# New orders of the instructions on all engines of an eight-core recurrent attention kernel

**Profile.** The page is one execution under the profiler, slowest core; times in us unless marked ns, Lnnn a source line. Parts: engine busy times, 40 slices in busy tenths (PEclk is TensorE's granted clock), DMA queues, the critical chain, the costliest instruction groups (busy, mean ns, idle before and its releaser), DMA issues.

```text
span 509.4 us, 22642 instructions; the slowest of 8 cores (507.2 to 509.4 us)
## 1 busy us (share of the span) xinstructions
PE 489.9 (96%) x9365; PEld 353.4 (69%) x9370; DVE 407.0 (80%) x732; ACT 349.0 (69%) x669; POOL 324.4 (64%) x361
## 2 busy tenths in 40 slices
PE   7889998899999999999999998999999999999997
PEld 3467674466677678767776777677777777678763
DVE  3755358888899889988899898898988998889443
ACT  2345444676687887878787778677877787787743
POOL 3013225787777769786788667787686977667420
PEclk9999999999999999999999999999999999999999
DMA  7700000116102211132321214210343002310100
GB/s 219 232 3 2 3 1 2 32 45 220 42 4 86 86 43 55 36 127 62 89 65 44 90 60 110 86 44 19 111 129 86 23 24 76 88 43 12 38 3 21
DMA packets 14901, 32.58 MB, mean 64 GB/s; under 512 B 2256, under 2 KB 3664, under 8 KB 14544
## 3 DMA queue, kind: packets, MB, share of 16 engines
q1 hardware_dynamic: 14800, 31.13, 20.6%
HBM read 19.07 MB, written 0.26 MB: 38 GB/s over the span
## 4 chain that ended last, share of the span: by engine, by line
PE 81%; DVE 7%; issue 4%; ACT 3%; POOL 1%; POOLq 0%; DVEq 0%; ACTq 0%
PE front L1026 24%; PE so L1094 8%; PE tp L1103 8%; PE tq L1038 8%; PE so L1062 6%; PE front L1126 5%; PE so L914 4%; PE tp L1076 4%; PE front L1134 4%; DVE rots L718 2%; PE so L1055 2%; PE front L876 1%; ACT vbuf L506 1%; PE tp L930 1%; PE front L862 1%
## 5 line engine op out<-in xcount | busy, mean ns | idle before, releaser
L1026 PE MATMUL front<-wattn,x 128*128 128x512 f32 x288 | 146.2, 602 | 2.2 <-DVE rots L718 1.5
L432 POOL TENSOR_TENSOR rots<-rots,rn 128x512 f32<-128x512 f32 x96 | 99.1, 1043 | 53.8 <-DVE rn L742 50.0
L424 POOL TENSOR_TENSOR rots<-rots 128x512 f32<-128x512 f32 x96 | 120.7, 1275 | 3.8 <-DVE rots L718 3.8
L718 DVE TENSOR_TENSOR rots<-front,ltable 128x1024 f32<-128x1024 f32 x96 | 114.9, 1217 | 0.5 <-POOL rots L424 0.2
L444 POOL TENSOR_TENSOR p<-p,rinv 128x512 f32<-128x512 f32 x48 | 50.0, 1043 | 43.7 <-DVE rinv L774 43.7
L559 ACT ACTIVATE sq<-front 128x512 f32<-128x512 f32 x96 | 57.2, 596 | 20.8 <-PE front L1026 20.6
L1094 PEld LDWEIGHTS so<-pT,vbuf 64*64 64x64 f32 x3072 | 49.3, 134 | 22.5 <-ACT pT L592 20.4
L454 ACT ACT_TABLE_LOAD x47 | 60.3, 1283 | 1.6 <-PEq L1220 0.8
L1038 PE MATMUL tq<-ident,rots 128*128 128x128 f32 x384 | 59.1, 276 | 0.0
L726 DVE TENSOR_REDUCE n<-sq 128x16 f32<-128x1024 f32 x48 | 58.3, 1215 | 0.4
L1026 PEld LDWEIGHTS front<-wattn,x 128*128 128x128 f32 x288 | 44.8, 190 | 16.3 <-issue 15.1
(11 more groups left out here) (141 smaller groups left out, 824.7 us busy)
## 6 DMA issues: line engine op xcount, KB each, us to landing
vbuf<-vbuf SPq DMA_DIRECT2D x48, 192.0 KB, 2.4
wattn<-in_wattn SPq DMA_DIRECT2D x20, 256.0 KB, 3.5
wattn<-in_wattn SPq DMA_DIRECT2D x2, 1664.0 KB, 11.6
wffn<-in_wffn SPq DMA_DIRECT2D x6, 537.5 KB, 6.3
wattn<-in_wattn SPq DMA_DIRECT2D x6, 512.0 KB, 5.3
vbuf<-vbuf SPq DMA_DIRECT2D x36, 64.0 KB, 2.2
wattn<-in_wattn SPq DMA_DIRECT2D x4, 384.0 KB, 3.7
vbuf<-in_mask SPq DMA_DIRECT2D x1, 864.0 KB, 7.8
```

Of the source, the lines that this page charges most:

```text
L424: nc.gpsimd.tensor_tensor(own, own, other, ALU.add).then_inc(added, 1)
L432: nc.gpsimd.tensor_tensor(r3, r3, rn[:, n % 2, at:at + H // 2].unsqueeze(2).broadcast_to([128, H // 2, DH]), ALU.mult).then_inc(normed, 1)
L718: nc.vector.tensor_tensor(rots[:, qk::2, part].rearrange("p k (h d) -> p k h d", d=DH), src.unsqueeze(1).broadcast_to([128, 2, H // 2, DH] ...
L1026: mm(pj[:, i % 2, :], x[:, 128 * t:128 * t + 128], wattn[:, l % 2, 512 * i:512 * i + 512], start=True, stop=True).then_inc(proj_ready, 1)
```

**Old kernel.**

| | before |
|---|---|
| median of 3 runs | 512.45 us |
| the profiled execution's own time | 511.15 us |
| its span, slowest core | 509.4 us |
| TensorE (PE) busy | 489.9 us, 96% |
| VectorE (DVE) busy | 407.0 us, 80% |
| ScalarE (ACT) busy | 349.0 us, 69% |
| GpSimd (POOL) busy | 324.4 us, 64% |
| TensorE's granted clock, mean | 0.999 |

**Task.**

```python
xn = layernorm(x)                                  # (8, 512, 128), one of the 8 per core
s = causal_attention(xn, 16 heads of 8) @ Wo + bo  # the gate branch
y = xn
for i in range(6):                                 # the recurrent branch
    a = shift_tokens(y)                            # half of the features one token later
    q, k, v = split(a @ Wqkv[i])                   # 16 heads of 64
    q, k = rotary(l2norm(q) * q_scale[i]), rotary(l2norm(k) * k_scale[i])
    y = local_attention(q, k, v, window=32) @ Wo[i] + y
    h = layernorm_affine(shift_tokens(y)) @ W1[i] + b1[i]
    y = (h[:, :341] * gelu(h[:, 341:])) @ W2[i] + b2[i] + y
out = x + s * silu(y)
```

**Change tried.** All tables of numbers are set anew, for all five engines. Beside them `MOVED` gives each engine an own shift of each piece of a job, one set for jobs 0 to 2 and one for each of jobs 20, 21, 22 and 23. The sum of both is sorted as before. `g_low` and `g_high` of a light unit now both raise `f_scored`, and the maxima wait for two counts a unit, so that either may come first. No instruction that computes is added or taken away. Of the table the diff below shows the ends of VectorE's and TensorE's lists; of the shifts it shows VectorE's sets for jobs 20, 21, 22 and 23 and TensorE's for job 23, with the beginnings of those for jobs 20 and 21, in this order.

```diff
@@ -34,74 +34,246 @@
 TIMES = {
...
     "dve": [
...
-        ("norms", 0, -73.042), ("proj", 3, -71.519), ("norms", 1, -70.838), ("norms", 2, -68.302),
-        ("norms", 3, -67.608), ("g_query", 14, -67.477), ("g_max", 15, -67.176), ("g_query", 15, -65.878),
-        ("score", 0, -51.537), ("g_norm", 3, -46.738), ("sum", 0, -45.503), ("score", 1, -45.245),
-        ("sum", 1, -44.603), ("wo", 0, -28.032), ("var", 0, -26.485), ("wide", 0, -20.638),
-        ("up", 0, -9.633), ("down", 0, -8.420),
...
+        ("score", 0, -33.076), ("g_norm", 3, -30.227), ("sum", 0, -28.897), ("score", 1, -27.775),
+        ("sum", 1, -26.046), ("wo", 0, -10.925), ("var", 0, -9.032), ("wide", 0, -4.036),
+        ("up", 0, 7.102), ("down", 0, 8.443),
     ],
     "pe": [
...
-        ("g_turn", 14, 255.054), ("proj", 4, 256.142), ("g_shift", 28, 259.833), ("g_value", 13, 261.223),
-        ("turn", 0, 261.562), ("proj", 5, 261.590), ("g_turn", 15, 262.732), ("turn", 1, 263.438),
-        ("g_shift", 29, 265.518), ("g_shift", 30, 266.225), ("turn", 2, 267.409), ("g_shift", 31, 268.228),
-        ("g_value", 14, 268.953), ("turn", 3, 269.239), ("g_value", 15, 270.027), ("score", 0, 272.563),
-        ("g_tile", 3, 274.641), ("score", 1, 274.646), ("g_norm", 3, 277.086), ("turnp", 0, 281.237),
-        ("pv", 0, 282.944), ("turnp", 1, 284.118), ("pv", 1, 287.045), ("g_wo", 0, 287.966),
-        ("wo", 0, 291.558), ("mean", 0, 297.562), ("wide", 0, 301.196), ("up", 0, 306.622),
-        ("down", 0, 313.392),
...
+        ("score", 1, 321.777), ("g_tile", 3, 322.326), ("g_norm", 3, 323.670), ("turnp", 0, 328.215),
+        ("pv", 0, 330.224), ("turnp", 1, 331.980), ("pv", 1, 334.087), ("g_wo", 0, 336.533),
+        ("wo", 0, 338.393), ("mean", 0, 342.721), ("wide", 0, 347.535), ("up", 0, 353.556),
+        ("down", 0, 360.501),
     ],
 }
+ZONES = [[0, 3], [20, 21], [21, 22], [22, 23], [23, 24]]
+MOVED = {
...
+    "dve": [
+        {
...
+        {
+            ("down", 0): 14.399, ("norms", 0): -1.925, ("norms", 1): 0.339, ("norms", 2): 1.552,
+            ("norms", 3): 2.026, ("proj", 0): 0.372, ("proj", 1): 2.004, ("proj", 2): -0.761,
+            ("proj", 3): 0.597, ("score", 0): -0.743, ("score", 1): 0.001, ("squares", 0): -0.797,
+            ("squares", 1): -1.942, ("sum", 0): -0.307, ("sum", 1): 0.620, ("up", 0): 0.462,
+            ("var", 0): 1.016, ("wide", 0): 0.860, ("wo", 0): -0.347,
+        },
+        {
+            ("down", 0): 6.173, ("norms", 0): -1.922, ("norms", 1): -0.993, ("norms", 2): -0.649,
+            ("norms", 3): -1.405, ("proj", 0): -0.500, ("proj", 1): 0.042, ("proj", 2): -2.045,
+            ("proj", 3): -0.557, ("score", 0): 1.683, ("score", 1): 1.126, ("squares", 0): -2.518,
+            ("squares", 1): -2.810, ("sum", 0): 0.378, ("sum", 1): -0.273, ("up", 0): -0.592,
+            ("var", 0): 4.530, ("wide", 0): 2.827, ("wo", 0): -0.269,
+        },
+        {
+            ("down", 0): 21.644, ("norms", 0): 0.282, ("norms", 1): 0.237, ("norms", 2): 1.840,
+            ("norms", 3): 0.875, ("proj", 0): -0.460, ("proj", 1): -0.102, ("proj", 2): -0.590,
+            ("proj", 3): 0.375, ("score", 0): 2.793, ("score", 1): 1.751, ("squares", 0): -1.076,
+            ("squares", 1): -0.343, ("sum", 0): 1.696, ("sum", 1): 1.836, ("up", 0): 3.385,
+            ("var", 0): 5.027, ("wide", 0): 5.922, ("wo", 0): 0.025,
+        },
+        {
+            ("down", 0): 54.983, ("norms", 0): 1.761, ("norms", 1): 1.240, ("norms", 2): 1.547,
+            ("norms", 3): 1.177, ("proj", 0): -1.423, ("proj", 1): -1.104, ("proj", 2): -0.685,
+            ("proj", 3): 1.809, ("score", 0): 1.168, ("score", 1): 1.574, ("squares", 0): -1.402,
+            ("squares", 1): -1.670, ("sum", 0): -0.886, ("sum", 1): 3.673, ("up", 0): 29.664,
+            ("var", 0): 33.061, ("wide", 0): 34.243, ("wo", 0): 9.683,
+        },
+    ],
+    "pe": [
...
+        {
+            ("down", 0): 3.648, ("mean", 0): 0.745, ("proj", 0): -0.124, ("proj", 1): 0.343,
+            ("proj", 2): -0.627, ("proj", 3): 0.178, ("proj", 4): -1.071, ("proj", 5): -2.858,
+            ("pv", 0): 0.977, ("pv", 1): 0.321, ("score", 0): 0.981, ("score", 1): 0.987,
...
+        {
+            ("down", 0): -0.668, ("mean", 0): 1.436, ("proj", 0): -0.221, ("proj", 1): -0.131,
+            ("proj", 2): -1.280, ("proj", 3): -0.106, ("proj", 4): 1.235, ("proj", 5): -0.027,
...
+        {
+            ("down", 0): 41.698, ("mean", 0): 15.214, ("proj", 0): 1.610, ("proj", 1): 0.556,
+            ("proj", 2): 0.378, ("proj", 3): 1.374, ("proj", 4): 1.985, ("proj", 5): -1.429,
+            ("pv", 0): -2.304, ("pv", 1): -1.187, ("score", 0): 1.387, ("score", 1): -0.439,
+            ("turn", 0): -0.697, ("turn", 1): -1.149, ("turn", 2): 0.877, ("turn", 3): 2.329,
+            ("turnp", 0): -3.761, ("turnp", 1): -3.075, ("up", 0): 45.680, ("wide", 0): 20.080,
+            ("wo", 0): 8.785,
+        },
+    ],
+}
 
 
 def plan(engine):
 
-    parts = [(PERIOD * n + at, kind, n, i) for kind, i, at in TIMES[engine]
-             for n in range(1 if kind.startswith("g_") else NJOBS)]
+    def moved(kind, n, i):
+        return sum(table.get((kind, i), 0.0) for (first, end), table in zip(ZONES, MOVED[engine]) if first <= n < end)
+
+    parts = [(round(PERIOD * n + at + moved(kind, n, i), 3), kind, n, i) for kind, i, at in TIMES[engine] if not kind.startswith("g_")
+             for n in range(NJOBS)]
+    parts += [(at, kind, 0, i) for kind, i, at in TIMES[engine] if kind.startswith("g_")]
     return [part[1:] for part in sorted(parts)]
 
 
@@ -677,7 +849,7 @@
             def maxima(u):
                 t, j = F_UNITS[u]
                 nk = 128 * (t + 1)
-                dve.wait_ge(f_scored, u + 1)
+                dve.wait_ge(f_scored, u + 1 if u < ALONE else ALONE + 2 * (u - ALONE + 1))
                 dve.wait_ge(f_max_turned, past(u - 1))
                 if u < ALONE:
                     nc.vector.reduce_max(most1[:, u % 2, :].rearrange("p (g c) -> p g c", c=32)[:, :, CH],
@@ -879,8 +1051,7 @@
                     for r, rows in enumerate(ROWS):
                         done = mm(fb[:, r, 256 * a + nk - 128:256 * a + nk], causal_h[rows, 0, part, :], causal_h[rows, 1, part, :],
                                   start=False, stop=(part == 1))
-                if a:
-                    done.then_inc(f_scored, 1)
+                done.then_inc(f_scored, 1)
```

More of the change, by code:

```diff
@@ L36 @@
         ("shift", 0, -38.500), ("shift", 1, -36.984), ("load", 0, -36.000), ("load", 1, -28.000),
-        ("g_load", 0, -4.640), ("wo", 0, 60.127), ("down", 0, 89.943),
+        ("g_load", 0, -4.640), ("wo", 0, 63.390), ("down", 0, 89.935),
     ],
     "pool": [
-        ("g_keep", 16, -137.949), ("g_keep", 17, -131.527), ("g_keep", 18, -131.371), ("g_keep", 19, -122.172),
-        ("g_keep", 20, -115.502), ("g_keep", 21, -109.939), ("g_keep", 22, -108.723), ("g_keep", 23, -82.011),
-        ("g_keep", 24, -69.454), ("tables", 0, -64.239), ("add", 0, -49.896), ("add", 1, -46.168),
@@ L43 @@
[L43 to L47, removed]
+        ("g_keep", 16, -124.197), ("g_keep", 17, -119.445), ("g_keep", 18, -94.374), ("g_keep", 19, -70.532),
@@ new lines @@
+        ("g_keep", 20, -60.520), ("g_keep", 21, -57.651), ("g_keep", 22, -39.288), ("g_keep", 23, -31.236),
+        ("g_keep", 24, -29.000), ("tables", 0, -26.008), ("add", 0, -11.020), ("add", 1, -7.933),
+        ("g_keep", 25, -7.594), ("g_keep", 26, -7.571), ("add", 2, -7.500), ("scale", 0, -1.937),
+        ("g_keep", 27, -1.482), ("scale", 1, -0.984), ("add", 3, 1.829), ("tail", 0, 1.975),
+        ("scale", 2, 2.434), ("g_keep", 28, 3.957), ("scale", 3, 6.283), ("g_keep", 29, 7.713),
+        ("g_keep", 30, 8.007), ("g_keep", 31, 9.424), ("sum", 0, 18.260), ("sum", 1, 21.988),
@@ L48 @@
+        ("rstd", 0, 37.409),
     ],
     "act": [
[L50 to L54, removed]
@@ L61 @@
-        ("pv", 1, 63.466), ("g_sa", 0, 68.991), ("mean", 0, 70.580), ("up", 0, 86.674),
+        ("g_out", 7, -172.283), ("g_exp", 16, -165.359), ("g_tile", 1, -159.567), ("g_exp", 17, -128.486),
+        ("g_exp", 18, -99.167), ("g_out", 8, -87.423), ("g_exp", 19, -83.507), ("g_exp", 20, -63.561),
+        ("g_out", 9, -42.638), ("g_exp", 21, -13.039), ("g_exp", 22, -7.968), ("g_exp", 23, 3.976),
+        ("g_out", 10, 10.833), ("g_out", 11, 46.949), ("proj", 0, 48.111), ("proj", 1, 49.781),
+        ("g_exp", 24, 50.320), ("g_exp", 25, 50.693), ("proj", 2, 51.967), ("proj", 3, 55.059),
@@ new lines @@
+        ("g_tile", 2, 55.132), ("g_exp", 26, 55.282), ("g_exp", 27, 56.534), ("g_out", 12, 58.696),
+        ("seed", 0, 59.026), ("proj", 4, 61.355), ("turn", 0, 62.686), ("g_exp", 28, 63.302),
+        ("g_out", 13, 64.569), ("proj", 5, 64.726), ("turn", 1, 69.432), ("g_exp", 29, 70.184),
+        ("g_exp", 30, 71.838), ("turn", 2, 72.532), ("g_exp", 31, 73.886), ("g_out", 14, 74.211),
```

(181 more changed lines are left out.)

20 lines of the change are left out of this document (1 added, 19 removed).

**Forecast.** TensorE was taken to bound most of the kernel, leaving only the two ends to win: 1.3 us at the end plus 1.1 us at the start, 2.4 us off 512.45, gives 510.1 us, range 508.0 to 512.7 us.

**After the run.** The kernel needs nearly the same time, 0.29% more.

The changed kernel takes 513.81 us (median of 18 runs) beside 512.31 us of the kernel before on the same chips: a ratio of 1.0029, 95% interval 1.0022 to 1.0037. It is slower by about 1.5 us, where 510.1 us had been forecast. The times given are medians of all executions and the ratios compare only those that no lowered clock made slow, so a ratio is not always the quotient of the two times beside it.

The account below looks back on a forecast made before the run.

Parts of the forecast that it names:

- the start: From 35 to 180 us, where gate units mix into the first jobs: 1.1 us won, a sixth of TensorE's lacking 6.65 us.
- the end: Last jobs: two exchanges, on TensorE and VectorE, together worth 1.66 us, of which 1.3 us was taken.
- The middle: TensorE busy for all 60.00 us from 180 to 240 us, so a new order of the same instructions can't shorten it.
- The first: TensorE's down product of job 20 goes behind job 23's last projection: ScalarE's copy and exponent up to 0.94 us sooner.
- The second exchange of the prediction: VectorE's addition of job 21's down product goes behind the last softmax: the last chain comes 0.72 us sooner.
- The way to the other side: At the start TensorE waits for a softmax or gate units' copy: lack grows 3.3 us, giving 514.4 us; slower 0.12.

**Why the prediction was wrong.**

**The main cause: the new order at the start loses time.** The prediction gave the start a win of 1.1 us, a sixth of the time that TensorE lacked there, without having read which pieces change places. This is the step that failed. The first rotary product of job 1 came at 93.2 us against 91.8 us (medians of the cores), a loss of 1.4 us that no later stage gave back. From 35 us to this product TensorE stood for 4.9 us, where it had stood for 3.8. With only the gate pieces and the first three jobs put back in the old order the kernel took 0.9989 of the time of the kernel before (0.9978 to 1.0000), where the whole change took 1.0029: so without this part the change isn't slower than the kernel before. In that trace the loss of 1.4 us was gone; the run times moved by 2.0 us, and the 0.6 us between are not explained, but lie within the intervals. The other way round, with only the start changed and the old order behind it, the product came at 93.17 to 93.49 us again on the four cores with a granted clock of 1.00 up to there.

How far the three parts missed, by the times between the first rotary products of neighbouring jobs: the start +1.4 us where -1.1 had been forecast, the jobs between +0.3 where nothing had been, and the end -0.4 where -1.3 had been. At the start the rows show three places where TensorE stands with its neighbour in the list depending on it through ScalarE: a gate unit's values followed at once by their transpose (0.54 us), and pairs of shifted scores that follow each other and wait for ScalarE's exponent (0.63 and 0.57 us, where the second of these pairs waited 0.47 us before). They were read from the trace and not undone one by one, so which exchange costs how much stays open. That both halves of a light unit's scores now signal costs nothing to be seen: the run with the old start kept it.

**The middle was taken for fixed, since TensorE is busy there without a break. It isn't.** The change moved one short transpose of each job from in front of the values to in front of a projection, and the distance from job to job (from one job's first rotary product to the next one's) grew from 16.52 to 16.63 us in most of the jobs, with no wait in the rows. With this transpose alone put back in jobs 3 to 17, the distances fell to 16.52 or 16.53 us, by 1.26 us in all, and the ratio fell from 1.0029 to 1.0007 (0.9997 to 1.0017). Busy time only says that the last matmul hasn't ended, not that the next one started as early as it could. The middle came out even all the same, 266.44 us against 266.24 us for jobs 4 to 20: before, five distances were 0.35 us longer, at projections that waited up to 0.16 us for a rotary product, and the new order shortened four of them to the common distance and left the fifth 0.35 us longer. What the other half of the 0.35 us is, the rows do not say. It isn't the transpose that did so, as the four stayed short with it put back; the new orders of GpSimd and VectorE are the candidates, as ScalarE's is the same in these jobs (GpSimd now takes the last addition and the copy of the keys' tail earlier, VectorE the third of the four pieces of the norms). This wasn't tried alone. With the transpose back, jobs 4 to 20 took 265.28 us, 0.96 less than before: so a new order can shorten the middle, which the prediction had ruled out.

**At the very end one of two exchanges paid, and in part.** The prediction added two exchanges, 0.94 us and 0.72 us, and took 1.3 us of them. The first, TensorE's down product of job 20 moved behind the last projection, so that ScalarE's copy of the projected values and an exponent behind it would come sooner, was worth nothing on balance. ScalarE's copy behind that projection did begin sooner after job 23's own first rotary product (13.50 against 14.22 us), but that product came 0.76 us later. After job 22's first rotary product the copy began at 30.78 us against 30.74 before, and TensorE's last transpose of keys at 36.73 us against 36.67. Moving a piece of work within a full engine's list doesn't take it away. ScalarE's second exponent of job 22 came 0.23 us earlier (31.26 against 31.49 us), but not because of the copy: VectorE's maximum ahead of it began 0.38 us earlier, since VectorE's addition of job 20 now stands behind it. The second exchange of the prediction, VectorE's addition of job 21 moved behind the last softmax, paid 0.40 us of its 0.72 us: the last maximum began 43.66 us after job 22's first rotary product against 44.06 us, and the final addition 61.81 against 62.21 us. A part of what it had held up was held by other things: VectorE's residual addition of job 22 now stands between the sum of the first softmax and this maximum.

**A loss ahead of the end was missed.** The distance of jobs 22 and 23 grew from 16.52 to 17.28 us, where TensorE takes a transpose of job 22 before two projections of job 23; this is read from the lists and wasn't undone alone. The rest from there to the end is 1.20 us shorter, so the end as a whole wins 0.44 us. With only the last four jobs changed, this whole stretch came out 0.3 us shorter than before, while a bad seam ahead of it cost 2.9 us.

**The way to the other side was named rightly, and given too small a chance.** The prediction said that TensorE might have to wait in line at the start for a softmax or a copy of a gate unit. That is what happened. It priced this at 3.3 us and gave "slower" a chance of 0.12; it cost 1.4 us (1.1 us by TensorE's lack alone). Two wins read from single rows had been carried into the chances as if they stood for the whole new order.

**What to carry to other kernels.**

When all orders change at once, compare the distance from job to job first, each stage by itself and as the smallest over the cores: it shows losses of 0.1 us that run times can't, and it told a bad seam (1.9 us) apart from the effect under study (1.4 us). On a full engine a piece of work that only moved saved nothing here; what showed was whether neighbours in its list depend on each other through another engine (0.54 to 0.63 us of standing at each of three places), and that even the place of one short transpose can cost (0.11 us a job) without a wait or a gap in the rows. A hybrid of two orders should keep every pair in an order that at least one of them has: three hybrids that didn't lost 1.9, 2.9 and 8.3 us at the seam, and two that did lost nothing there.

**What the hardware showed.**

A step between two pieces of TensorE depends on the neighbour, with no wait and no idle time in the rows. On core 3 of the changed kernel the weight load of the projection behind the single transpose began at 408.17 us, only 0.03 us ahead of its matmul:

```profile
408.00 0.33 PE L1288 MATMUL front<-ident,xs 128*128 128x128 f32 x1
408.20 1.10 PE L1197 MATMUL front<-wattn,x 128*128 128x512 f32 x2
...
408.17 0.30 PEld L1197 LDWEIGHTS front<-wattn,x 128*128 128x128 f32 x2
```

In the kernel before, behind four transposes, the load began at 406.91 us for a matmul at 407.02, 0.11 us ahead. The Trainium skill, page "TensorE: Matmul & The Clock Gate", section "Step-by-step: what each phase is for", says that TensorE pulls weight loads ahead of matmuls in flight; the rows agree, with a lead of 0.11 us behind four transposes and of 0.03 us behind one. The loads of the values have no lead in either place: on this core they begin with their matmuls, at 408.52 us behind the single transpose before and at 409.67 us behind four transposes after. What takes the 0.11 us a job stays open. The semaphore waits of the projection may be what takes it, but the values, which stood behind the single transpose before, wait for as many.

There are also pauses in the middle of a piece that waits for nothing. Core 3 of the kernel before, and core 2 of the changed one, at the second values of job 3:

```profile
161.12 1.11 PE L1094 MATMUL so<-pT,vbuf 64*64 64x32 f32 x59
163.46 0.31 PE L1094 MATMUL so<-pT,vbuf 64*64 64x32 f32 x5 [1.22 <-issue]
```

```profile
162.68 1.11 PE L1265 MATMUL so<-pT,vbuf 64*64 64x32 f32 x59
165.13 0.31 PE L1265 MATMUL so<-pT,vbuf 64*64 64x32 f32 x5 [1.33 <-issue]
```

The place is the same, behind 59 of 64 matmuls, in both kernels, on the five cores of each that pause there; the length goes from 0.16 to 1.33 us, and three cores of each show no such pause. Against the smallest distances jobs 3 to 20 took 0.35 to 1.63 us longer on the cores of the kernel before, and 0.55 to 3.57 us longer in the profiled execution of the changed one; this pause is a part of that. A fixed place in the instruction stream would fit the fetching of instructions. The Trainium skill, page "Runtime: NRT & Kernel Launch", section "Instruction fetch mechanics", says that an engine's instructions come in blocks over a DMA queue, and that crossing a block is mostly hidden; no run here shows whether these pauses are such crossings. What sets their length stays open, and with it the part of the run times that the distances don't explain.
